# A rebuilt passage from the first attention to the first expert tiles, and result additions in tiles of their own

## What was changed

The turn of the attention's output to token rows goes in seven batches of two or three tiles in one bank each, by a product with nine of each 32 columns of the identity in place of a whole transposition, and the division takes a batch at a time. The first half's items start two steps of the loop sooner (`FIRST_BATCH`); the freed last two steps take the turn of the second half's first four tiles, the first half's counts and one transposition of quotients. Behind the loop the rest is reordered, the residual goes by chunks with the statistics, and the splat's transposes, copies and sums no longer wait for the slots. At the tiles' end addition and statistics of a chunk are put beside tiles of their own, POOL's power comes one send earlier, and the norm stands beside the tile after the statistics. Banks are assigned anew.

```diff
-RESULTS_AT = 19
+RESULTS_AT = 18
...
+Y_BATCH = ((0, 3, 4), (3, 6, 5), (6, 8, 6), (8, 10, 5), (10, 12, 6), (12, 14, 0), (14, 16, 1))
...
+FIRST_BATCH = (HALVES - 1) * MT - 4
...
-                if n == MTILES - 3:
+                if n == MTILES - 4:
                     L = lnb[:, 0]
                     pool.wait_ge(sem("ln_var"), B + 2)
...
+        take_yT(2)
+        take_y(GROUPS * QH - 1)
+        take_yT(3)
+        take_gauss(0)
+
+        act.activation(warm[:], eps[:], ACT.Sqrt)
+        take_msaT(2)
+        take_gauss(1)
+        take_msaT(3)
         second_half_norm(tmp_tok, moe_tok)
...
+        def turn_y(i):
+
+            lo, hi, bank = Y_BATCH[i]
+            if i < 3:
+                pe.wait_ge(sem("y_taken"), NG * QH)
+                pe.wait_ge(sem("ring_taken"), turn_place(HALVES - 1) + (1 if i == 2 else 0))
+            elif i < 5:
+                pe.wait_ge(sem("y_taken"), GROUPS * QH - 1)
+                pe.wait_ge(sem("msaT_ready"), QH)
+            else:
+                pe.wait_ge(sem("y_taken"), GROUPS * QH)
+                pe.wait_ge(sem("scores_taken"), GROUPS * STEPS * 2)
             for t in range(lo, hi):
...
+                    at = ((t - lo) * NG + g) * HG * (DK + 1)
+                    m = pe.matmul(ps[:, bank, at:at + HG * (DK + 1)].rearrange("p (h r) -> p h r", r=DK + 1),
+                                  Yraw[g][:, t * P:(t + 1) * P],
+                                  ident[:].rearrange("p (h r) -> p h r", r=32)[:, :, 0:DK + 1], start=True, stop=True)
+            m.then_inc(sem("y_tok_in_psum"), 1)
...
             if k == 0:
+                turn_y(0)
+            elif k == 1:
+                turn_y(1)
+            elif k == 2:
                 sum_gate()
...
+                turn_y(2)
...
+            elif k == 10:
+                turn_y(3)
+                turn_y(4)
+            elif k == 11:
+                route_counts("m0", COUNT_BANK[0], 0, MT)
+                turn_quotients(2)
...
-                first_batch(n - (HALVES - 1) * MT + 2)
...
+                first_batch(n - FIRST_BATCH)
...
+        turn_y(5)
+        turn_y(6)
+        project_y(2)
+        turn_quotients(3)
+        turn_gauss(0)
+        project_y(3)
         turn_msa(2)
+        turn_gauss(1)
         turn_msa(3)
         gate(2)
         gate(3)
-
-        pe.wait_ge(sem("slots_ready"), 1)
...
+        splat_sums(0, 4)
         route_counts("m0", COUNT_BANK[1], MT, MT)
...
+        splat_sums(4, NT)
...
             values_and_gate(k)
+        pe.wait_ge(sem("tile_ys_ready"), FIRST_TILE["m0"] + MTILES)
...
         quotients_of(0)
+        max_rows(HALVES - 1)
+        quotients_of(1)
+        quotients_of(2)
+        gate_row()
         turned("yT_in_psum", YT_BANK, "yT_ready")
-        residuals(0)
-        ln_stats(moe_tok, lo=0, hi=MT, done="h2_var")
+        ln_stats(moe_tok, chunk=residual, lo=0, hi=MT, done="h2_var")
         turned("msaT_in_psum", MSA_BANK, "msaT_ready")
         dve.wait_ge(sem("h2_scale"), 1)
-        gate_logits(0)
...
-        quotients_of(1)
+        gate_logits(0)
+        quotients_of(3)
+        quotients_of(4)
         route_slots("m0", COUNT_BANK[0], MT)
-        residuals(1)
-        ln_stats(moe_tok, lo=MT, hi=NT)
+        quotients_of(5)
+        quotients_of(6)
+        ln_stats(moe_tok, chunk=residual, lo=MT, hi=NT)
...
-            elif RESULTS_AT <= i < RESULTS_AT + QH:
-                add_results(i - RESULTS_AT)
-                if i == RESULTS_AT + QH - 1:
+            elif RESULTS_AT <= i < RESULTS_AT + 2 * QH:
+                c, by = divmod(i - RESULTS_AT, 2)
+                if by == 0:
+                    add_results(c)
+                else:
+                    results_stats(c)
+                if i == RESULTS_AT + 2 * QH - 1:
                     stats1(0)
...
+            elif i == RESULTS_AT + 2 * QH:
+                norms1(0)
...
-        norms1(0)
         take_logits(0)
-        add_results(2)
-        add_results(3)
+        for c in range(QH, NCH):
+            add_results(c)
+            results_stats(c)
         stats1(1)
```

More of the change, by code:

```diff
@@ L104 @@
 LEAD_MX, LEAD_MXN, LEAD_R = 4, 4, 52
-YT_BANK, PROJ_BANK, MSA_BANK, GATE_BANK, COUNT_BANK = (6, 4, 6, 7), (5, 6, 2, 3), (4, 6, 7, 1), (5, 6), (4, 7)
+Y_BATCH = ((0, 3, 4), (3, 6, 5), (6, 8, 6), (8, 10, 5), (10, 12, 6), (12, 14, 0), (14, 16, 1))
+YT_BANK, PROJ_BANK, MSA_BANK, GATE_BANK, COUNT_BANK = (4, 5, 5, 6), (6, 4, 2, 3), (5, 6, 0, 1), (4, 2), (4, 5)
+GAUSS_BANK, SUM_BANK = 7, (6, 7)
+FIRST_BATCH = (HALVES - 1) * MT - 4
 AHEAD = 5
@@ L147, in ring_before, with y_batches @@
     return next((q for q in range(r - 1, -1, -1) if ring_bank(q) == ring_bank(r)), -1)
-def y_bank(t):
-    return MX + t % 3 if t < MT else t % 4
+def y_batches(tiles):
+    return sum(1 for lo, hi, bank in Y_BATCH if lo < tiles)
 def turn_place(X):
@@ L305, in build @@
     assert at <= gauss_at
-    rden = sb("rden", [P, 2, H, 1])
+    rden = sb("rden", [P, 2, 3, H, 1])
     route = sb("route", [P, 4, NT, E])
@@ L1031, in _, with take_yT, take_msaT, take_gauss @@
                     take_y(n // MT - 1)
-        take_y(GROUPS * QH - 1)
-        for c in range(QH, NCH):
+        def take_yT(c):
             act.wait_ge(sem("yT_in_psum"), c + 1)
             act.activation(hT[:, c * CH:(c + 1) * CH], ps[:, YT_BANK[c], :], ACT.Copy).then_inc(sem("yT_ready"), 1)
-        act.activation(warm[:], eps[:], ACT.Sqrt)
-        for c in range(QH, NCH):
+        def take_msaT(c):
             act.wait_ge(sem("msaT_in_psum"), c + 1)
             act.activation(hT[:, c * CH:(c + 1) * CH], ps[:, MSA_BANK[c], :], ACT.Copy).then_inc(sem("msaT_ready"), 1)
+        def take_gauss(c):
+            act.wait_ge(sem("gauss_in_psum"), c + 1)
+            act.activation(gauss[:, 8 * c:8 * c + 8, :], ps[:, GAUSS_BANK, :].rearrange("p (n s) -> p n s", s=S),
+                           ACT.Copy).then_inc(sem("gauss_ready"), 1)
+        take_yT(2)
[6 more added lines that the diff above has]
+        take_msaT(3)
         second_half_norm(tmp_tok, moe_tok)
[L1046 to L1049, removed]
         def expert_gelu(tag, n, s, func, bias):
@@ L1352, in sum_gate @@
             pe.wait_ge(sem("gate_sums_ready"), 1)
-            pe.matmul(ps[:, 6, 0:2 * E], ones[:], gate_wb[:], start=True, stop=True) \
+            pe.matmul(ps[:, 6, CH - 2 * E:CH], ones[:], gate_wb[:], start=True, stop=True) \
                 .then_inc(sem("gate_sums_in_psum"), 1)
-        def turn_y(lo, hi):
-            for t in range(lo, hi):
[L1359 to L1365, removed]
-                for g in range(NG):
-                    m = pe.transpose(ps[:, y_bank(t), g * P:(g + 1) * P], Yraw[g][:, t * P:(t + 1) * P], ident[:])
-                m.then_inc(sem("y_tok_in_psum"), 1)
+        def turn_y(i):
[9 more added lines that the diff above has]
+                pe.wait_ge(sem("scores_taken"), GROUPS * STEPS * 2)
+            for t in range(lo, hi):
+                for g in range(NG):
+                    at = ((t - lo) * NG + g) * HG * (DK + 1)
[3 more added lines that the diff above has]
+            m.then_inc(sem("y_tok_in_psum"), 1)
         def turn_quotients(c):
-            pe.wait_ge(sem("quotients"), max(4 * c + 4, MT if c else 6))
+            pe.wait_ge(sem("quotients"), y_batches(4 * c + 4))
             for t in range(4 * c, 4 * c + 4):
@@ L1379, in project_y @@
             pe.wait_ge(sem("yT_ready"), c + 1)
-            pe.wait_ge(sem("quotients"), MT if c < QH else NT)
+            if c == 0:
+                pe.wait_ge(sem("gate_sums_ready"), 2)
+                pe.wait_ge(sem("quotients"), y_batches(MT))
             for t in range(4 * c, 4 * c + 4):
@@ L1405, in route_counts @@
             pe.wait_ge(sem("chosen"), RUN[tag] if tag == "m1" else lo // MT + 1)
+            if tag == "m0" and lo:
+                pe.wait_ge(sem("yT_ready"), QH + 1)
             pe.matmul(ps[:, bank, 0:n * E], earlier[:], chosen[:, lo:lo + n].rearrange("p t e -> p (t e)"),
@@ L1455, in _, with turn_gauss, splat_sums @@
                 max_ahead(2 * (n + MT + AHEAD) + 1)
-                first_batch(n - (HALVES - 1) * MT + 2)
[L1459 to L1466, removed]
+                first_batch(n - FIRST_BATCH)
+        def turn_gauss(c):
+            if c == 0:
+                pe.wait_ge(sem("y_taken"), GROUPS * QH)
+                pe.wait_ge(sem("gaussT_ready"), NCH)
+            else:
+                pe.wait_ge(sem("gauss_ready"), c)
+            for t in range(8 * c, 8 * c + 8):
+                m = pe.transpose(ps[:, GAUSS_BANK, (t % 8) * S:(t % 8 + 1) * S], gaussT[:, t * P:(t + 1) * P],
+                                 ident[0:S, 0:S])
+            m.then_inc(sem("gauss_in_psum"), 1)
+        def splat_sums(lo, hi):
+            for n in range(lo, hi):
+                b, t = divmod(n, MT)
+                if t == 0:
+                    pe.wait_ge(sem("gauss_ready"), b + 1 if b == 0 else 2)
+                    if b == 0:
```

(51 more changed lines are left out.)

## What the kernel has to compute

```python
xn = layernorm(x)
# splat attention, 64 splats
gauss = amp * exp(-0.5 * dist2(xn, splats) / scales**2)
attn = gauss @ gauss.T; attn /= attn.sum(-1) + 1e-8
splat = (attn @ (xn @ Wv)) @ Wo
# feed-forward part: 16-head attention, then one of 8 experts per token
h = xn + msa(layernorm(xn) * w1 + b1)
h = h + moe(layernorm(h) * w2 + b2)   # argmax of the gate, two products with a gelu
x = x + splat + h
xn = layernorm(x)                     # layer 1: window attention and experts
...
```

## Where the time went without the edit

| | before |
|---|---|
| median of three runs | 990.76 us |
| profiled execution, its own time | 990.46 us |
| its span | 988.7 us |
| granted TensorE clock, mean | 0.946 |
| PE busy | 899.5 us (91%) |
| DVE busy | 809.3 us (82%) |
| ACT busy | 616.8 us (62%) |
| POOL busy | 454.8 us (46%) |

### Its profile

The page is one execution under the profiler, slowest core; times in us unless marked ns, Lnnn a source line. Parts: engine busy times, 40 slices in busy tenths (PEclk is TensorE's granted clock), DMA queues, the critical chain, the costliest instruction groups (busy, mean ns, idle before and its releaser), DMA issues.

```text
span 988.7 us, 21855 instructions
## 1 busy us (share of the span) xinstructions
PE 899.5 (91%) x7985; PEld 451.9 (46%) x7985; DVE 809.3 (82%) x1733; ACT 616.8 (62%) x936; POOL 454.8 (46%) x722
## 2 busy tenths in 40 slices
PE   4879999999999999987987899999999999997983
PEld 2312222222222223477974455555555555553973
DVE  6588999999999997474735888899899998996576
ACT  7656777777777777631355566565666656564941
POOL 3033000100001002343541499997878778786594
PEclk9578999999999999976998999999999999998997
DMA  3334821020212000152227111100000000001113
GB/s 89 100 90 115 144 80 53 23 73 6 70 33 75 2 2 3 38 162 55 65 77 221 34 36 35 36 29 27 25 26 27 24 27 24 27 19 34 39 41 104
DMA packets 71148, 54.12 MB, mean 55 GB/s; under 512 B 8931, under 2 KB 65235, under 8 KB 71043
## 3 DMA queue, kind: packets, MB, share of 16 engines
q1 hardware_dynamic: 67971, 47.25, 17.7%
q0 software_dynamic: 3072, 5.48, 1.8%
HBM read 38.73 MB, written 13.69 MB: 53 GB/s over the span
## 4 chain that ended last, share of the span: by engine, by line
PE 67%; DVE 11%; POOL 10%; issue 6%; ACT 3%; DMA 1%; POOLq 1%; SPq 1%; DVEq 0%; ACTq 0%
PE ps L1320 13%; PE ps L1303 11%; PE ps L1685 9%; PE ps L1270 8%; PE ps L1648 8%; PE ps L1661 3%; PE ps L1636 3%; DVE mx_halves L1846 2%; PE ps L1669 2%; PE ps L1522 2%; PE ps L1532 2%; POOL arena L830 1%; DVE z_and_den L2218 1%; POOL arena L812 1%; DVE key_max L2181 1%
## 5 line engine op out<-in xcount | busy, mean ns | idle before, releaser
L1846 DVE TENSOR_REDUCE mx_halves<-ps 128x1 f32<-128x512 f32 x512 | 328.6, 686 | 24.1 <-PE ps L1270 20.7
L1027 ACT ACTIVATE arena<-ps 128x1024 f32<-128x1024 f32 x256 | 248.1, 1021 | 96.0 <-PE ps L1303 96.0
L2181 DVE TENSOR_REDUCE key_max<-ps 128x64 f32<-128x1024 f32 x128 | 156.5, 1224 | 26.1 <-PE ps L1648 18.6
L1320 PE MATMUL ps<-arena 128*32 128x512 f32 x1024 | 137.2, 608 | 0.0
L1153 ACT ACTIVATE arena<-ps 128x1024 f32<-128x1024 f32 x128 | 131.1, 1024 | 9.7 <-PE ps L1669 7.8
L1303 PE MATMUL ps<-arena 123*128 123x512 bf16 x512 | 135.3, 387 | 0.1
L1648 PE MATMUL ps<-arena 64*128 64x256 f32 x1024 | 132.0, 377 | 1.1 <-POOL arena L812 1.0
L1162 ACT ACTIVATE xnT_and_red<-ps 128x256 f32<-128x256 f32 x128 | 49.2, 384 | 130.5 <-DVE xnT_and_red L2210 130.5
L731 POOL CAST max_parts<-neg_max 128x16 bf16<-128x16 f32 x16 | 3.1, 193 | 268.5 <-DVE neg_max L1835 268.5
L1270 PE MATMUL ps<-arena 48*128 48x512 bf16 x512 | 103.0, 403 | 12.8 <-DVE mx_halves L1846 10.8
L1648 PEld LDWEIGHTS ps<-arena 64*128 64x128 f32 x1024 | 97.7, 187 | 10.2 <-ACT arena L1145 2.4
(11 more groups left out here) (322 smaller groups left out, 1323.9 us busy)
## 6 DMA issues: line engine op xcount, KB each, us to landing
arena<-v_padded SPq DMA_DIRECT2D x128, 64.0 KB
arena<-in_L_ffn_w SPq DMA_DIRECT2D x2, 2048.0 KB, 9.0
arena<-in_L_ffn_w SPq DMA_DIRECT2D x16, 256.0 KB, 6.7
m_tokens_sorted<-xnT_and_red SPq DMA_DIRECT2D x2, 1548.0 KB, 16.2
arena<-m_tokens_sorted SPq DMA_DIRECT2D x48, 64.5 KB, 1.9
arena<-q_parts SPq DMA_DIRECT2D x32, 96.0 KB
arena<-q_parts SPq DMA_DIRECT2D x80, 32.0 KB
arena<-k_parts SPq DMA_DIRECT2D x24, 96.0 KB
```

Of the source, the lines that this page charges most:

```text
L1027: act.activation(probs[:, k % 2, 2 * pair:2 * pair + 2, :], ps[:, 2 * pair:2 * pair + 2, :], ACT.Exp, scale=SCALE) \
L1320: mm = pe.matmul(ps[32 * h:32 * h + 32, YB, :], Vg[:, G % RING, m, h, :], probs[:, n % 2, h, :], start=m == 0, stop=m == MT - 1)
L1846: dve.tensor_reduce(mxh[:, X % 2, i % 2, i // 2:i // 2 + 1], ps[:, ring_bank(r), :], AX, ALU.max, negate=True).then_inc(sem("ring_taken"), 1)
L2181: dve.tensor_reduce(cmax[:, n % 2].rearrange("p (g s) -> p g s", s=TB), ps[:, t:t + 2, :].rearrange("p a (g s j) -> p (a g) s j", s=TB, j= ...
```

## Expected

It took a serial passage behind the first attention's loop, not any engine's load, to set the end. From 990.8 us it subtracted 5.5 (first tile) and 2.5 (tiles' end): 982.8, predicted 983 us, 978 to 989 in 8 of 10 cases.

## Timing with the edit

New time over old: 1.0034, so close to no change.

| | before | after |
|---|---|---|
| median | 987.38 us (20 runs) | 990.30 us (20 runs) |
| range | 984.87 to 991.19 us | 987.34 to 996.47 us |
| profiled execution: time, span | 990.46, 988.7 us | 989.50, 987.7 us |

The ratio after to before is 1.0034, with a 95% interval of 1.0020 to 1.0047: the change makes the kernel about 3 us slower. Of the three runs of the kernel before that stood ahead of the prediction (median 990.76 us), two are the highest of the twenty.

A forecast was written before the change was run, and what follows sets the result against it.

The forecast's parts named there:

- sixteen turning matmuls (four tiles), the counts and one transposition in the loop: First attention's loop, where TensorE is the limit: this work moved into it was estimated to cost 2.5 us.
- the first tile comes 5.5 us sooner: Passage behind the first attention's loop: second residual and routing about 4 us earlier, splat path perhaps 7 us shorter; 5.5 us taken.
- POOL's scatters would then bind the first tile: Ahead of the first expert tile: eight scatters between 440 and 450 us follow the routing and limit the gain to 5.5 us.
- the tiles' end gives 3 us to layer 1's first transposition and 2.5 us in the end: Expert tiles' end: spread additions and earlier POOL power bring that transposition 3 us sooner; later result stores leave 2.5 us.
- the 2 us of the forecast: Expert tiles' end: the two additions with their statistics, from 499.89 us on, were said to hold TensorE up about 2 us.
- Its way to slower: Attention's last steps and tile loop: engine waits, with an unshortened scatter path, would give about 994 us; slower had chance 0.08.
- TensorE waiting in order for quotients and counts: Attention's last steps: new waits of in-order TensorE would stall them; part of the way to about 994 us.
- VectorE waiting for POOL's power inside the tiles and holding back the last results: Expert tile loop: this wait would delay the last results; part of the way to about 994 us.
- It started from 990.8 us: Whole kernel: the time of the kernel before from which the forecast subtracted its gains.

## Looking back

### Why the prediction was wrong

The main cause of the slower time is the form of the turn. The change turns the attention's output to token rows by ordinary float32 products with part of the identity, where the kernel before transposed. Each product is two records on TensorE and a transposition is one, and a record costs 0.11 us whether it moves 36 columns or 128; the 16 tiles cost 7.1 us more. With the turn by transpositions again, and all else of the change kept, the kernel took 983.12 us, 7.2 us less than the changed kernel's 990.30 and 0.9938 of the kernel before. With products in place of transpositions in the kernel before, and nothing else changed, it took 994.05 us, 6.2 us more than the kernel before.

The stretch from one common place in the attention's loop (a pair of ScalarE's exponentials, called the mark) to the first expert tile shows the parts, one trace of each kernel: the rest of the rebuilt passage takes 4.15 us off (74.48 to 70.33 us, with transpositions), the second record adds 7.26 us (77.59 us with products of 128 columns), and the products of 36 columns, with which the granted clock of TensorE fell twice, add 2.77 us (80.36 us). Together that is 5.9 us, of which the tiles' stage behind gave 2.3 us back in the traces of before and after. In the medians of the runs the last of these parts is only 0.5 us (990.30 against 989.85 us with 128 columns).

Point by point:

- The prediction held that sixteen turning matmuls (four tiles), the counts and one transposition in the loop cost about 2.5 us. This is the step that failed. From the mark to the loop's end (ScalarE's last copy of the attention's output out of PSUM) the kernel took 9.4 us longer (36.67 to 46.09 us), and with transpositions 2.5 us longer (39.19 us): the estimate was that of a kernel whose turns were still transpositions. For the second record of each product the sum held nothing, neither on these four tiles, nor on the eight of the first half, which turn in the loop before and after, nor on the four behind it. At 0.45 us a tile that is 5.4 us in the loop and 1.8 us behind it; the other 1.5 us in the loop came with the 36 columns and the clock (44.62 us with 128 columns). The trace of before already showed the difference: in the loop's chain a chunk's transposition is 4 records and 0.59 us, its projection by a float32 product of the same 128 columns 8 records and 1.09 us.
- It did not foresee that the clock could fall inside the loop while TensorE was busy without a gap. In the changed kernel's trace it fell from 1.00 to a mean of 0.83 from 415 to 425 us, and the scores and values of one step took 3.13 us in place of 1.86.
- It held that the first tile comes 5.5 us sooner, by routing that moves under the loop. Behind the loop's end the passage did get shorter, by 3.5 us with the products and by 6.7 us with transpositions; less the 2.5 us in the loop that is 4.15 us. With transpositions this mechanism holds, at a size 1.35 us too large; in the kernel as changed the turn took more than all of it.
- It held that POOL's scatters would then bind the first tile. They did not: the last was issued at 453.41 us, and the first tile's transposition at 459.02 us waited for VectorE's division of the splat's result. The chain of waits there is VectorE's routing until 446 us, which holds the copies of the splat's sums behind it, and then the splat's last products, 7.26 us at a clock of 0.50.
- It held that the tiles' end gives 3 us to layer 1's first transposition and 2.5 us in the end. The first came as 2.80 us in the changed kernel's trace and 1.9 us in that of this part alone, though TensorE's idle time at the two additions before was 0.40 and 0.73 us, 1.1 us and not the 2 us of the forecast. The second did not come: the kernel before with this part alone took 987.52 us, 0.9999 of the kernel before (0.9985 to 1.0014). VectorE's next additions wait 2.1 to 2.2 us for the last tiles' results to be stored and loaded, and with this part alone their last store is issued only 0.5 us sooner after the first tile than before (55.28 us against 55.76).
- Its way to slower had two parts. TensorE waiting in order for quotients and counts is not what happened: between the loop's last records TensorE has no idle time over 0.4 us on the chain except for the last copy itself. VectorE waiting for POOL's power inside the tiles and holding back the last results did happen: it waits 1.84 us, then does the norm, and only then takes the last results, after which the last stores, their transfers and the addition of the results follow in the changed kernel's chain. The tiles' stage got shorter all the same; no run measured what this wait costs.
- It started from 990.8 us, 3.4 us above the median of twenty runs. That the kernel with transpositions took 983.12 us, where 983 us were forecast, is therefore luck in part: the forecast gain was 8.0 us, and that kernel's was 4.7 us by the medians (983.12 against 987.86 us measured beside it) and 6.1 us by the ratio of 0.9938.

The Trainium skill's page "TensorE: Matmul & The Clock Gate" (Terms) says that on trn2 a matmul instruction has a transpose mode that is four times faster for FP32. The traces agree on the direction, with a factor of about two here: 0.93 us against 0.49 us for a tile, since it is two records against one and each takes 0.11 us.

Left open: why the time of the changed kernel falls into two groups (13 runs from 987.3 to 991.5 us and 7 from 992.8 to 996.5 us). With products of 128 columns the upper group is absent in ten runs, and the seven show a mean granted clock of 0.945 to 0.949 where the others show 0.947 to 0.959; that fits a clock that falls for longer in some executions, but no profile of a run of the upper group of the changed kernel was taken. The placement of products in the loop was not isolated either: with the work of the loop's last two steps put behind the loop the kernel took 997.19 us, but that also put ScalarE's last copy of the output behind a wait for the moved work.

### What to carry to other kernels

Before a transposition is replaced by a product with part of the identity, count the records in the trace, not the columns: a float32 product stands there twice, a transposition once, and fewer columns saved nothing here, since a record took the same time at 36 as at 128. When work moves into a loop that an engine already fills, price it by the records of its new form. A gain ahead of a transfer is worth only what the transfer's own start gains, so read when the last store is issued before counting it.

### What was not expected of the hardware

The granted clock of TensorE fell from its upper level (2.4 GHz, 1.00) to its lower one (1.2 GHz, 0.50) while the engine ran without a gap: in the changed kernel's trace between 418 and 418.5 us, toward the end of 4.04 us of products of 36 columns, and again at about 428.5 us, at the end of 3.76 us of them. In the run with part of that work put behind the loop (997.19 us) it fell between 426.5 and 427 us, but there TensorE had stood idle since 425.98 us; the 32 such records that followed took 7.04 us. With the same number of records at 128 columns (989.85 us) and with transpositions (983.12 us) it stayed at 1.00 through the loop's end. These are single traces, and what makes the clock fall is not shown. And a matrix record of 36 columns took the same 0.11 us in sequence as one of 128.
